# A Mamba layer with experts: GpSimd's products made 1024 columns wide, with three pairs of slots on each side

## The chip, the cores and the metric

The kernel runs on one core of a Trainium2 chip. The metric is device microseconds (us) of one execution. The names of the engines in the profile: PE is TensorE, PEld its weight loads, DVE is VectorE, ACT is ScalarE, POOL is GpSimd, SP is SyncE, which issues most DMAs.

## The reference, cut to what matters

Sixteen sequences of 128 tokens go through an embedding lookup, one Mamba block (model width 256, inner width 512, 16 states) and one layer of eight experts with the best two chosen per token. The change lies in the scan over the states:

```python
dt = softplus(dt @ W_dt + b_dt)                      # inner width 512
A = -jnp.exp(A_log)
deltaA = jnp.exp(dt[..., None] * A)
deltaBu = dt[..., None] * Bm[:, :, None, :] * xconv[..., None]
_, h = associative_scan(combine, (deltaA, deltaBu), axis=1)   # h[t] = deltaA[t]*h[t-1] + deltaBu[t]
y = jnp.einsum('bldn,bln->bld', h, Cm) + xconv * Dskip
y = y * silu(z)
out = jnp.einsum('bld,od->blo', y, W_out) + residual
```

After it come a layer norm, the router's logits (softmax, best two of eight), and the experts with their GELU.

## The kernel before, in words

The program has three stages: a front part (embedding, norms, first projection, convolution, time steps), the scan stage, and the expert stage. Of these the change touches the scan stage alone, from 194 us to about 596 us with its end.

The scan stage takes the sequences in NG = 4 groups of four. A group has 64 **tiles** (16 states n times four blocks d of 128 inner channels); a tile is 128 channels by 512 columns (four sequences of 128 tokens). There are 256 tiles, numbered u; v is the number within a group. For a tile:

- ACT scales the turned input dt*x by a column of B (`with_b`, line 676) and computes the decay exp(dt*A) (`decay_of`, line 682). In its order `with_b` is 8 tiles ahead and the decay 4 tiles ahead of the step number. The with_b of every fourth tile waits until PE has turned back all four tiles of the state before, which frees the buffer.
- PE turns the scaled input back into one of three PSUM banks (`turn_back`, line 1229, four transposes). At step u it does tile u+3, and waits until the scan of tile u has freed the bank.
- DVE scans the tile (line 927) from the decay in SBUF and the input in PSUM, into an h buffer.
- POOL multiplies h by a row of C that was spread over all partitions (`product`, line 497), from the h buffer into a g buffer.
- PE adds g, turned, into the y banks (`y_add`, line 1242, four transposes), Y_LAG = 2 tiles behind the step.

Between the tiles of group g stands the rest of group g-1, at positions v that a table at the top of the kernel gives: y is copied out of its four banks (`y_out`, half by ACT at line 687, half by DVE at line 932, position EVAC_AT), turned back (1262), gated (937), multiplied by W_out (`mix`, 1145) and normalised (`statistics` 944 and 947 on DVE; `root` 502 and 505 on POOL, the power -1/2 of the variance; `third_norm` 954 on DVE), copied (693), turned (1286), copied (`x2T_copy`, 698), multiplied by the router's weights (`logits`, 1145 with router_sb) and copied (703). Then POOL forms the next group's dt*x (`next_dtu`, 515), PE turns it (1220) and ACT copies it (`dtuT_copy`, 667). All of these share one PSUM bank, bank7, one after another.

Every engine carries out its instructions in the order written; semaphores make it wait for the others. PE's first y_add of a new group waits until both halves of y are out of the banks, and everything behind it on PE waits too. The scan of tile u waits for the product of tile u-4, which frees the h buffer (HSL = 4), and the product of tile u waits for the y_add of tile u-5 (GSL = 5).

Of the kernel before, what the change touches and what calls it, by code (L numbers as in the profile page):

```python
# [5 lines left out]
ALU = mybir.AluOpType  # L6
ACT = mybir.ActivationFunctionType
# [32 lines left out]
def tower_kernel(nc, ids, emb_w, ln_w, ln_b, w_in, conv_w, conv_b, w_xp, w_dt, b_dt, a_log, d_skip,  # L40
# [23 lines left out]
    HSL = 4  # L64
    GSL = 5
# [4 lines left out]
    Y_LAG = 2  # L70
# [3 lines left out]
    EVAC_AT = 2  # L74
    YT_AT = [4, 6, 8, 10]
    GATE_AT = [6, 8, 10, 12]
    MIX_FROM = [14, 28]
    STATS_AT = [24, 39]
    ROOT_AT = [24, 39]
    NORM_AT = [26, 41]  # L80
    H2_AT = [27, 42]
    SKIP_AT = [24, 25, 26, 27, 38, 39, 40, 41]
    X2T_AT = [43, 45]
    X2C_AT = [44, 46]
    LOGIT_AT, LOGC_AT = [47, 48], 49
    DTU_AT = [41, 43, 48, 50]
    DTT_AT = [51, 53, 55, 57]
    DTC_AT = [52, 54, 56, 58]
# [8 lines left out]
    with ctx:  # L97
# [41 lines left out]
        xt = sb("xt", [P, 2, C])  # L139
# [18 lines left out]
        def carve(*shape):  # L158
# [8 lines left out]
            elif len(shape) == 3:  # L167
# [31 lines left out]
        dtuT = carve(2, GT, DI)  # L199
# [13 lines left out]
        x2T = turn_sb.rearrange("p d w -> p (d w)")[:, GT * C:2 * GT * C]  # L213
# [200 lines left out]
        def _(pool):  # L414
# [93 lines left out]
            def next_dtu(g, d):  # L508
# [912 lines left out]
```

## Time and profile before

| | us |
|---|---|
| median of 3 runs | 934.22 (933.18 to 935.10) |
| profiled execution, whole | 933.45 |
| its span, first to last instruction | 931.5 |
| busy PE, PEld | 746.3, 633.2 |
| busy DVE, ACT, POOL | 557.0, 563.1, 520.8 |

"Busy" says when an engine had an instruction in work, and an average over the span mixes stages. In the scan stage POOL, DVE, ACT and PE all work most of the time, so what counts there is who waits for whom; in the expert stage, after about 600 us, PE is busy nearly always and the others a third of the time.

### The profile page before, as it was taken

How to read it: one execution, taken by the hardware profiler on the slowest of the kernel's cores; microseconds unless marked ns; L12 is line 12 of the kernel's file. 1: busy time of each engine (PE TensorE's matmuls, PEld its weight loads, DVE VectorE, ACT ScalarE, POOL GpSimd, SP SyncE). 2: the span in 40 equal slices, each digit the busy share in tenths (PEclk: the TensorE clock that was granted, in tenths of full speed). 3: DMA queues.
4: the chain of work that ended last, by engine and by line, in shares of the span. 5: the costliest groups of instructions: out<-in, count | busy, mean ns of one | idle time of the engine just before them, and what ended most of it. 6: DMA issues, size and time to landing. Idle time of an engine off the chain costs nothing.

```text
span 931.5 us, 15296 instructions
## 1 busy us (share of the span) xinstructions
PE 746.3 (80%) x4818; PEld 633.2 (68%) x4819; DVE 557.0 (60%) x924; ACT 563.1 (60%) x845; POOL 520.8 (56%) x434
## 2 busy tenths in 40 slices
PE   0787796078887998799879986348999999999993
PEld 0333342067676887688768874348999999999992
DVE  2838683579978997899789982462333333333331
ACT  0256856489988898889888970005444444444430
POOL 4405255569997999799979990001333333333331
PEclk9987987589998999999989996779999999999997
DMA  6110000101111113411441330606422222222223
GB/s 127 25 22 1 1 2 1 32 25 57 47 46 43 49 47 136 131 51 47 136 121 51 102 113 1 182 13 199 127 34 36 43 34 34 34 39 40 34 28 107
DMA packets 45868, 55.85 MB, mean 60 GB/s; under 512 B 15408, under 2 KB 33328, under 8 KB 45664
## 3 DMA queue, kind: packets, MB, share of 16 engines
q1 hardware_dynamic: 37568, 42.97, 15.2%
q0 software_dynamic: 8256, 12.33, 8.2%
q8 instruction: 24, 0.39, 0.2%
q14 instruction: 20, 0.16, 0.1%
HBM read 45.71 MB, written 11.67 MB: 62 GB/s over the span
## 4 chain that ended last, share of the span: by engine, by line
PE 55%; ACT 20%; DVE 11%; POOL 6%; issue 5%; DMA 1%; SPq 1%; POOLq 0%; DVEq 0%; ACTq 0%
PE bank L1145 40%; ACT arena L676 8%; ACT arena L682 7%; PE bank L1229 7%; PE bank L1242 5%; DVE hT L927 2%; DVE arena L858 2%; POOL arena L462 1%; PE bank L1351 1%; DVE h_own L927 1%; POOL rstdg L449 1%; PE bank L1262 1%; DMA router_sb<-in_router 1%; SPq L322 1%; DVE arena L937 1%
## 5 line engine op out<-in xcount | busy, mean ns | idle before, releaser
L676 ACT ACTIVATE arena<-arena 128x512 f32<-128x512 f32 x256 | 181.4, 711 | 33.2 <-PE bank L1229 31.2
L682 ACT ACTIVATE arena<-arena 128x508 f32<-128x508 f32 x256 | 179.9, 706 | 11.1 <-DVE arena L908 11.1
L1229 PE MATMUL bank<-ident,arena 128*128 128x128 f32 x1024 | 161.4, 282 | 21.3 <-ACT arena L676 10.9
L927 DVE TENSOR_TENSOR_SCAN hT<-arena,bank 128x512 f32<-128x512 f32 x128 | 152.2, 1207 | 16.3 <-PE bank L1229 7.9
L546 POOL DMA_INDIRECT sums<-yt,to_u x39 | 61.9, 1588 | 174.2 <-DVE from_u L1097 85.9
L1229 PEld LDWEIGHTS bank<-ident,arena 128*128 128x128 f32 x1024 | 122.6, 145 | 44.1 <-ACT arena L676 23.5
L1145 PEld LDWEIGHTS bank<-xT,arena 128*128 128x128 f32 x1248 | 146.9, 194 | 7.2 <-ACT arena L748 3.4
L1145 PE MATMUL bank<-xT,arena 128*128 128x128 f32 x1248 | 147.4, 277 | 4.7 <-ACT xT L743 4.7
L1104 DVE TENSOR_TENSOR bank<-bank,b1T 128x512 f32<-128x512 f32 x78 | 54.6, 700 | 82.4 <-PE bank L1145 82.4
L748 ACT ACTIVATE arena<-arena 128x2048 f32 x39 | 74.5, 1910 | 37.4 <-SPq L406 29.8
L927 DVE TENSOR_TENSOR_SCAN h_own<-arena,bank 128x512 f32<-128x512 f32 x64 | 77.4, 1209 | 7.3 <-ACT arena L682 3.2
L1116 DVE TENSOR_TENSOR yt<-bank,h_res 128x256 f32<-128x256 f32 x39 | 16.6, 425 | 107.2 <-PE bank L1145 107.2
L927 DVE TENSOR_TENSOR_SCAN arena<-arena,bank 128x512 f32<-128x512 f32 x64 | 77.2, 1207 | 5.7 <-ACT arena L682 4.6
L1145 PE MATMUL bank<-arena 128*128 128x256 f32 (+3 forms) x224 | 67.7, 432 | 14.8 <-DVE arena L1084 10.0
L1145 PE MATMUL bank<-arena,hT 128*128 x320 | 72.5, 380 | 1.1 <-DVE yt L1118 1.1
L1242 PE MATMUL bank<-ident,arena 128*128 128x128 f32 x408 | 63.8, 280 | 11.0 <-ACT arena L687 7.4
L534 POOL DMA_INDIRECT xt<-expert_in,from_u x39 | 38.7, 993 | 59.2 <-DVE from_u L1097 47.9
L1145 PE MATMUL bank<-arena,hact 128*128 x304 | 68.8, 379 | 0.0
L756 ACT ACTIVATE hT<-bank 128x512 f32<-128x512 f32 x40 | 23.9, 597 | 72.3 <-DVE bank L1104 72.3
L497 POOL TENSOR_TENSOR arena<-hT,c_bc 128x512 f32<-128x512 f32 x51 | 65.4, 1293 | 1.8 <-DVE hT L927 0.9
L756 ACT ACTIVATE hact<-bank 128x512 f32<-128x512 f32 x38 | 22.7, 597 | 70.3 <-DVE bank L1104 70.3
L1145 PEld LDWEIGHTS bank<-arena,hT 128*128 128x128 f32 x320 | 59.2, 190 | 8.7 <-issue 1.5
(184 smaller groups left out, 1297.5 us busy)
## 6 DMA issues: line engine op xcount, KB each, us to landing
c_bc<-c_rows SPq DMA_DIRECT2D x64, 256.0 KB, 3.2
arena<-in_w SPq DMA_DIRECT2D x16, 1024.0 KB, 7.0
expert_in<-hact SPq DMA_DIRECT2D x4, 512.0 KB, 4.4
sums<-h_res SPq DMA_DIRECT2D x4, 512.0 KB, 5.3
arena<-in_w_in SPq DMA_DIRECT2D x1, 1024.0 KB, 5.3
h_res<-in_b SPq DMA_DIRECT2D x1, 1024.0 KB, 10.4
xt<-expert_in,from_u POOLq DMA_INDIRECT x39, 2.8
sums<-yt,to_u POOLq DMA_INDIRECT x39, 3.8
```

The source lines that it names most:

```text
L497: nc.gpsimd.tensor_tensor(g_buf[u % GSL], h_buf[u % HSL], c_bc[:, q % CSL, :], ALU.mult).then_inc(s["g_ready"], 1)
L534: nc.gpsimd.indirect_dma_start(out=xt[:, k, :], out_offset=None, in_=x2_dram, in_offset=bass.IndirectOffsetOnAxis(ap=from_u[k][:, :], axis ...
L546: nc.gpsimd.indirect_dma_start(out=sum_dram, out_offset=bass.IndirectOffsetOnAxis(ap=to_u[k][:, :], axis=0), in_=yt[:, k, :], in_offset=No ...
L676: nc.scalar.activation(wT[:, q % WSL, j, :], dtuT[:, g % 2, j, :], ACT.Copy, scale=bT[:, j, q:q + 1]).then_inc(s["wT_ready"], 1)
L682: nc.scalar.activation(seqs(decay[u % ASL])[:, :, 1:L], seqs(dt_sb[:, g, d, :])[:, :, 1:L], ACT.Exp, scale=a_sb[:, d, n:n + 1]).then_inc(s ...
L748: nc.scalar.activation(w1_now[:, k, :, :], w1_sb[:, bass.ds(e, 1), :, :].rearrange("p a k h -> p (a k) h"), ACT.Copy).then_inc(s["w1_moved ...
L756: nc.scalar.activation(hid[k][:, bass.ts(b, BANK)], up_ps[b][:, :], ACT.Gelu_apprx_tanh).then_inc(s["hid_ready"], 1)
L927: nc.vector.tensor_tensor_scan(h_buf[u % HSL], decay[u % ASL], dbt_ps[u % DSL][:, :], 0.0, ALU.mult, ALU.add).then_inc(s["scan_ready"], 1)
L1104: nc.vector.tensor_tensor(up_ps[b][:, :].rearrange("p (k t) -> p k t", t=P), up_ps[b][:, :].rearrange("p (k t) -> p k t", t=P), b1T[:, bas ...
L1145: return nc.tensor.matmul(dst, lhsT, rhs, start=first, stop=last)
L1229: ins = nc.tensor.transpose(dbt_ps[u % DSL][:, bass.ts(j, P)], wT[:, q % WSL, j, bass.ts(d, P)], ident[:, :])
L1242: ins = nc.tensor.matmul(y_ps[j][:, bass.ts(d, P)], g_buf[u % GSL][:, bass.ts(j, P)], ident[:, :], start=(n == 0 and d == 0), stop=(n == N ...
```

## The change

Nothing of the arithmetic changes. What the code does differently:

- One POOL instruction multiplies two neighbouring tiles (1024 columns); the row of C is read for both through a view with a middle dimension of stride 0. 128 products stand where there were 256. A pair is begun when the scan of its second tile has ended.
- h and g have three pairs of slots each (HSL 4 to 6, GSL 5 to 6).
- y_add runs four tiles behind the step (Y_LAG 2 to 4), y is copied out at v = 4 (before at 2), and the other positions move.
- The turned inputs dtuT lie in one buffer, no longer in two by turns; x2T has a buffer of its own with half the size, so that the router's logits are done half by half: turn, copy, multiply, copy, and again.

```diff
-    HSL = 4
-    GSL = 5
+    HSL = 6
+    GSL = 6
-    Y_LAG = 2
+    Y_LAG = 4
...
-    EVAC_AT = 2
+    EVAC_AT = 4
...
-    ROOT_AT = [24, 39]
-    NORM_AT = [26, 41]
+    ROOT_AT = [26, 40]
+    NORM_AT = [28, 42]
...
-            def product(u):
+            def products(u):
                 q, d = u // ND, u % ND
                 if d == 0:
                     pool.wait_ge(c_in[q % CSL], 16 * (q // CSL) + 16)
-                pool.wait_ge(s["scan_ready"], u + 1)
+                pool.wait_ge(s["scan_ready"], u + 2)
                 if u >= GSL:
-                    pool.wait_ge(s["g_used"], u - GSL + 1)
-                nc.gpsimd.tensor_tensor(g_buf[u % GSL], h_buf[u % HSL], c_bc[:, q % CSL, :],
-                                        ALU.mult).then_inc(s["g_ready"], 1)
+                    pool.wait_ge(s["g_used"], u - GSL + 2)
+                nc.gpsimd.tensor_tensor(g_pair[u // 2 % 3], h_pair[u // 2 % 3], bc(c_bc[:, q % CSL, :], 1, 2, GW),
+                                        ALU.mult).then_inc(s["g_ready"], 2)
...
-                    product(g * STEP_TILES + v)
+                    if v % 2 == 0:
+                        products(g * STEP_TILES + v)
...
             def dtuT_copy(g, j, source):
                 act.wait_ge(s["dtu_turned"], g * GT + j + 1)
-                nc.scalar.activation(dtuT[:, g % 2, j, :], source, ACT.Copy).then_inc(s["dtuT_ready"], 1)
+                if g > 0:
+                    act.wait_ge(s["wT_ready"], GT * (NS * g - 1) + j + 1)
+                nc.scalar.activation(dtuT[:, j, :], source, ACT.Copy).then_inc(s["dtuT_ready"], 1)
...
-            x2T_copy(NG - 1, 0)
-            x2T_copy(NG - 1, 1)
-            logits_copy(NG - 1)
+            for half in range(2):
+                x2T_copy(NG - 1, half)
+                logits_copy(NG - 1, half)
...
             def logits(g, half):
-                if half == 0:
-                    pe.wait_ge(s["x2T_ready"], 2 * g + 2)
-                for j in (2 * half, 2 * half + 1):
+                pe.wait_ge(s["x2T_ready"], 2 * g + half + 1)
+                for j in range(2):
...
             for half in range(2):
                 turn(NG - 1, half)
-            for half in range(2):
                 logits(NG - 1, half)
```

POOL's order around the first root of the second group, before (varh and rstdh are the two instructions of `root`; the other rows are products):

```order
156 L497 TENSOR_TENSOR yt<-arena,c_bc 128x512 [waits g_used,scan_ready]
157 L497 TENSOR_TENSOR arena<-h_own,c_bc 128x512 [waits g_used,scan_ready]
158 L497 TENSOR_TENSOR arena<-hT,c_bc 128x512 [waits g_used,scan_ready,c_in1]
159 L502 TENSOR_SCALAR varh<-mvh 128x2 [waits var3_ready]
160 L505 TENSOR_TENSOR rstdh<-varh,power 128x2 [waits pool_chain]
161 L497 TENSOR_TENSOR g_own<-hT,c_bc 128x512 [waits g_used,scan_ready]
```

And the same place in the changed kernel:

```order
114 L499 TENSOR_TENSOR arena<-arena,c_bc 128x1024 [waits scan_ready,g_used,c_in1]
115 L499 TENSOR_TENSOR rows_sb<-hT,c_bc 128x1024 [waits g_used,scan_ready]
116 L504 TENSOR_SCALAR varh<-mvh 128x2 [waits var3_ready]
117 L507 TENSOR_TENSOR rstdh<-varh,power 128x2 [waits pool_chain]
118 L499 TENSOR_TENSOR g_own<-arena,c_bc 128x1024 [waits scan_ready,g_used,c_in2]
```

The product ahead of the root was that of tile v = 24 and is now that of the tiles 26 and 27.

DVE's order at that place, in the changed kernel (SCALAR_TENSOR_TENSOR is the scan; BN_STATS and BN_AGGR are `statistics`, TENSOR_SCALAR is `third_norm`):

```order
252 L930 SCALAR_TENSOR_TENSOR hT<-arena,bank4 128x512 [waits g_ready,dbt_ready,decay_ready]
253 L947 BN_STATS st<-bank7 128x6 [waits mix_ready]
254 L947 BN_STATS st<-bank7 128x6
255 L950 BN_AGGR mvh<-st 128x2 [waits dve_chain]
256 L950 BN_AGGR mvh<-st 128x2
257 L930 SCALAR_TENSOR_TENSOR hT<-arena,bank5 128x512 [waits g_ready,dbt_ready,decay_ready]
258 L930 SCALAR_TENSOR_TENSOR arena<-arena,bank6 128x512 [waits g_ready,dbt_ready,decay_ready]
259 L957 TENSOR_SCALAR hact<-bank7,mvh,rstdh 128x256 [waits rstd3_ready]
```

Row 252 is the scan of tile 26, rows 257 and 258 those of tiles 27 and 28. Before, two scans stood at this place too, those of tiles 25 and 26; the norm thus still comes two scans behind the statistics.

PE's order at the group boundary, before (L1229 is turn_back, L1242 y_add, L1262 the turning of y):

```order
334 L1229 MATMUL bank<-ident,arena 128x128 [waits scan_ready,wT_ready]
336 L1242 MATMUL bank<-ident,g_own 128x128 [waits g_ready,y23_out,y01_out]
338 L1229 MATMUL bank<-ident,arena 128x128 [waits scan_ready,wT_ready]
340 L1242 MATMUL bank<-ident,xt 128x128 [waits g_ready]
342 L1229 MATMUL bank<-ident,arena 128x128 [waits scan_ready,wT_ready]
344 L1242 MATMUL bank<-ident,yt 128x128 [waits g_ready]
346 L1262 MATMUL bank<-ident,arena 128x128 [waits dtuT_ready,y23_out,y01_out]
```

And in the changed kernel (the lines are three higher):

```order
338 L1232 MATMUL bank<-ident,arena 128x128 [waits scan_ready,wT_ready]
340 L1245 MATMUL bank<-ident,arena 128x128 [waits g_ready,y23_out,y01_out]
342 L1232 MATMUL bank<-ident,arena 128x128 [waits scan_ready,wT_ready]
344 L1245 MATMUL bank<-ident,arena 128x128 [waits g_ready]
346 L1265 MATMUL bank<-ident,arena 128x128 [waits dtuT_ready,y23_out,y01_out]
```

The first row is the turn_back of tile v = 5 before and of v = 7 now; the first turning of y stands one step earlier behind the blocked y_add.

## Rows read from the trace of the kernel before

**Rows 1.** Busy time by stretch, the four groups: name, us busy (instructions), clock, DMA.
```profile
194.00:282.00 88.00, 74.33 (x576) 64.64 (x575) 80.42 (x67) 82.32 (x135) 86.59 (x71) 0.97 0.16 49
282.00:376.60 94.60, 82.01 (x644) 74.80 (x643) 81.09 (x82) 84.91 (x140) 86.51 (x73) 0.96 0.21 67
376.60:470.20 93.60, 82.14 (x643) 75.24 (x642) 81.20 (x82) 84.70 (x141) 86.52 (x73) 0.96 0.31 92
470.20:558.50 88.30, 77.70 (x604) 70.36 (x602) 76.62 (x80) 74.69 (x124) 78.67 (x66) 0.96 0.31 99
```

**Rows 2.** POOL in order of time: start us, us, instruction, idle before.
```profile
195.41 1.27 POOL L497 TENSOR_TENSOR xt<-hT,c_bc 128x512 f32<-128x512 f32 x1 [13.13 <-DVE hT L927]
...
281.92 1.27 POOL L497 TENSOR_TENSOR yt<-arena,c_bc 128x512 f32<-128x512 f32 x1
...
317.71 0.23 POOL L502 TENSOR_SCALAR varh<-mvh 128x2 f32<-128x2 f32 x1 [0.71 <-DVE mvh L947]
318.03 0.72 POOL L505 TENSOR_TENSOR rstdh<-varh,power 128x2 f32<-128x2 f32 x1
318.81 1.28 POOL L497 TENSOR_TENSOR g_own<-hT,c_bc 128x512 f32<-128x512 f32 x1
```

**Rows 3.** ACT in order of time, first and second group, the idle times.
```profile
253.92 0.71 ACT L676 ACTIVATE arena<-arena 128x512 f32<-128x512 f32 x1
254.54 0.70 ACT L682 ACTIVATE arena<-arena 128x508 f32<-128x508 f32 x1
256.01 0.72 ACT L676 ACTIVATE arena<-arena 128x512 f32<-128x512 f32 x1 [0.77 <-PE bank L1229]
...
264.64 0.72 ACT L676 ACTIVATE arena<-arena 128x512 f32<-128x512 f32 x1 [3.63 <-PE bank L1229]
...
290.03 0.72 ACT L676 ACTIVATE arena<-arena 128x512 f32<-128x512 f32 x1 [2.54 <-PE bank L1229]
...
323.99 0.72 ACT L676 ACTIVATE arena<-arena 128x512 f32<-128x512 f32 x1 [1.50 <-PE bank L1229]
...
359.11 0.73 ACT L676 ACTIVATE arena<-arena 128x512 f32<-128x512 f32 x1 [2.45 <-PE bank L1229]
```

**Rows 4.** Waits of all engines, 192 to 560 us: total, times, longest.
```profile
ACT arena L676 <- PE bank L1229: 31.2, 37, 3.6
```

**Rows 5.** DVE in order of time, a boundary, then statistics and norm.
```profile
282.22 1.29 DVE L932 COPY arena<-bank 128x512 f32<-128x512 f32 x2 [0.54 <-PE bank L1242]
...
316.58 0.76 DVE L944 BATCH_NORM_STATS2 st<-bank 128x6 f32<-128x256 f32 x2 [2.21 <-PE bank L1145]
317.38 0.25 DVE L947 BATCH_NORM_AGGREGATE mvh<-st 128x2 f32<-128x6 f32 x2
317.54 1.19 DVE L927 TENSOR_TENSOR_SCAN hT<-arena,bank 128x512 f32<-128x512 f32 x1
318.65 1.19 DVE L927 TENSOR_TENSOR_SCAN arena<-arena,bank 128x512 f32<-128x512 f32 x1
319.76 0.97 DVE L954 TENSOR_SCALAR hact<-bank,mvh,rstdh 128x256 f32<-128x256 f32 x2
```

**Rows 6.** PE and ACT in order of time at the first boundary.
```profile
285.22 1.05 ACT L687 ACTIVATE arena<-bank 128x512 f32<-128x512 f32 x2
286.32 1.11 PE L1242 MATMUL bank<-ident,g_own 128*128 128x128 f32 x4 [3.70 <-ACT arena L687]
287.23 1.06 PE L1229 MATMUL bank<-ident,arena 128*128 128x128 f32 x4
288.08 1.06 PE L1242 MATMUL bank<-ident,xt 128*128 128x128 f32 x4
...
292.38 0.47 PEld L1229 LDWEIGHTS bank<-ident,arena 128*128 128x128 f32 x4
292.82 0.47 PEld L1242 LDWEIGHTS bank<-ident,arena 128*128 128x128 f32 x4
```

**Rows 7.** All engines in order of time, the last tile and the last logits.
```profile
556.27 1.28 POOL L497 TENSOR_TENSOR xt<-h_own,c_bc 128x512 f32<-128x512 f32 x1
557.61 0.81 PE L1242 MATMUL bank<-ident,xt 128*128 128x128 f32 x4 [0.56 <-POOL xt L497]
...
589.82 1.11 PE L1286 MATMUL bank<-ident,hact 128*128 128x128 f32 x4 [0.69 <-ACT arena L698]
590.97 0.60 ACT L698 ACTIVATE arena<-bank 128x512 f32<-128x512 f32 x1 [1.20 <-PE bank L1286]
591.62 3.78 PE L1145 MATMUL bank<-router_sb,arena 128*128 128x128 f32 x16 [0.69 <-ACT arena L698]
595.52 0.20 ACT L703 ACTIVATE lg<-bank 128x32 f32<-128x32 f32 x1 [3.96 <-PE bank L1145]
```

More of the change, by code:

```diff
@@ L73, in tower_kernel @@
     U = NG * STEP_TILES
-    EVAC_AT = 2
[L75 to L78, printed above, removed]
-    ROOT_AT = [24, 39]
-    NORM_AT = [26, 41]
[L81 to L88, printed above, removed]
+    EVAC_AT = 4
+    YT_AT = [5, 7, 9, 11]
+    GATE_AT = [7, 9, 11, 13]
+    MIX_FROM = [15, 29]
+    STATS_AT = [26, 40]
+    ROOT_AT = [26, 40]
+    NORM_AT = [28, 42]
+    H2_AT = [28, 43]
+    SKIP_AT = [25, 26, 27, 28, 39, 40, 41, 42]
+    X2T_AT = [44, 48]
+    X2C_AT = [45, 49]
+    LOGIT_AT = [46, 50]
+    LOGC_AT = [47, 51]
+    DTU_AT = [42, 44, 46, 48]
+    DTT_AT = [52, 54, 56, 57]
+    DTC_AT = [53, 55, 57, 58]
     assert L == P and PR == R + 2 * NS and TILES % 2 == 1 and ND == GT and GW == BANK
@@ L198, in tower_kernel @@
         at[0] = front_at
-        dtuT = carve(2, GT, DI)
+        dtuT = carve(GT, DI)
         wT = carve(WSL, GT, DI)
@@ L202, in tower_kernel @@
         turn_sb = carve(ND, GW)
-        h_arena = carve(GW)
+        h_arena = carve(4, GW)
         g_arena = carve(2, GW)
+        x2T = carve(BANK)
         decay = [decay_all[:, k, :] for k in range(ASL)]
-        h_buf = [hT[:, 0:GW], hT[:, GW:2 * GW], h_arena, h_own[:, :]]
-        g_buf = [xt[:, :, :].rearrange("p k c -> p (k c)"), yt[:, :, :].rearrange("p k c -> p (k c)"),
-                 g_arena[:, 0, :], g_arena[:, 1, :], g_own[:, :]]
+        h_pair = [hT[:, :].rearrange("p (k w) -> p k w", w=GW), h_arena[:, 0:2, :], h_arena[:, 2:4, :]]
+        g_pair = [rows_sb[:, :, :].rearrange("p k c -> p (k c)").rearrange("p (k w) -> p k w", w=GW), g_own[:, :, :],
+                  g_arena]
+        h_buf = [h_pair[k // 2][:, k % 2, :] for k in range(HSL)]
+        g_buf = [g_pair[k // 2][:, k % 2, :] for k in range(GSL)]
         dtu = yg = turn_sb
@@ L570, in _ @@
             chain = Chain(act, s["act_chain"])
-            for ahead in ("logits_read", "xconv_ready", "step_read", "xT_ready"):
+            for ahead in ("xconv_ready", "step_read", "xT_ready"):
                 act.sem_inc(s[ahead], 1)
@@ L675, in with_b @@
                     act.wait_ge(s["dtuT_ready"], g * GT + (GT if g == 0 else j + 1))
-                nc.scalar.activation(wT[:, q % WSL, j, :], dtuT[:, g % 2, j, :], ACT.Copy,
+                nc.scalar.activation(wT[:, q % WSL, j, :], dtuT[:, j, :], ACT.Copy,
                                      scale=bT[:, j, q:q + 1]).then_inc(s["wT_ready"], 1)
@@ L697, in x2T_copy, with logits_copy @@
                 act.wait_ge(s["x2_turned"], 2 * g + half + 1)
[L698 to L703 removed]
+                nc.scalar.activation(x2T, o_ps[:, :], ACT.Copy).then_inc(s["x2T_ready"], 1)
+            def logits_copy(g, half):
+                act.wait_ge(s["logits_ready"], 2 * g + half + 1)
+                i = g * GT + 2 * half
+                nc.scalar.activation(lg[:, i:i + 2, :], o_ps[:, 0:2 * P].rearrange("p (i e) -> p i e", e=P)[:, :, 0:E],
                                      ACT.Copy).then_inc(s["logits_read"], 1)
@@ L725, in _ @@
                         x2T_copy(g - 1, X2C_AT.index(v))
-                    if g > 0 and v == LOGC_AT:
-                        logits_copy(g - 1)
+                    if g > 0 and v in LOGC_AT:
+                        logits_copy(g - 1, LOGC_AT.index(v))
                     if g + 1 < NG and v in DTC_AT:
@@ L919, in first_dtu @@
                     dve.wait_ge(s["dtu_turned"], j + 1)
[L920 removed]
+                    nc.vector.tensor_copy(dtuT[:, j, :], y_ps[j][:, :]).then_inc(s["dtuT_ready"], 1)
             def scan_of(u):
@@ L1296, in logits @@
                                  c == 0, c == KC - 1)
-                if half == 1:
-                    ins.then_inc(s["logits_ready"], 1)
+                ins.then_inc(s["logits_ready"], 1)
             pe.wait_ge(s["dt_ready"], 1 + NG * ND // 2)
```

24 lines of the change are left out of this document (7 added, 17 removed).

## The prediction, made before the changed kernel ran

> **What bounds the kernel now.** I read the busy times by stretch first, then each engine in order of time, then the waits. The four groups take 88.0, 94.6, 93.6 and 88.3 us, and in them POOL is busy 86.6, 86.5, 86.5 and 78.7 us, more than any other engine [rows 1]. In the first group POOL never pauses: from 195.41 to 281.92 us it begins 71 instructions [rows 1, 2] (67 products and the four dt*x, all 512 wide), so 70 steps of 1.236 us. ACT is close behind: it begins an instruction every 0.61 us [rows 3], so two per tile are 1.22 us. The gap between the two is 0.016 us a tile, 4 us over 256 tiles. So a faster POOL alone brings little per tile; what it can bring is the time that ACT stands idle, 31.2 us in all, waiting for PE's turn_back [rows 4]. 1.2 us of that lies at the start of the stage, which leaves 30. I therefore keep the account on ACT: stage time = ACT's own work + ACT's waits.
>
> Where ACT waits [rows 3]: 0.77 + 3.63 = 4.4 us at the end of group 0, where POOL has put four dt*x of 1.24 us between its products and the scans stop for lack of a free h buffer; in groups 1 and 2 the same place costs 2.45 and a half more, call it 2.9. 1.5 us in each of groups 1 to 3 behind the statistics, where DVE waits 2.21 us for the end of mix [rows 5]. 2.54 us and some following small ones, 4.0 in all, at each of three boundaries: PE stands 3.70 us before the first y_add of the new group until ACT, which is late, has copied its half of y, and then runs at the lower clock (turn_back and y_add begin 0.85 us apart, against 0.44 us at 292.4) [rows 6]. The small rest is 1.4 us a group. Group 1: 2.9 + 1.5 + 4.0 + 1.4 = 9.8 us.
>
> **Pairs.** A row prices a product at 1.236 us from start to start, 1.29 us by itself in the median. None shows a 1024-wide one, nor a stride-0 dimension. Above: two singles, 2.47 us, nothing saved (the stride-0 view could cost on top, and I let that in up to 2.6). Below: one whole small instruction saved, 0.23 us as for the 2-column one [rows 2], 2.25 us. I take 2.30: the starts show 0.05 us of each instruction overlapped, so 0.17 to 0.18 of the 0.23 is saved. As a duration it is 2 x 1.29 - 0.23 = 2.36 us. Over 128 pairs that saves POOL 22 us, but the path at most what ACT waits for.
>
> What a pair ends at, by a page: the Trainium skill, GPSIMD Engine Reference, section 3.1, puts a two-input operation at about 2.5 cycles of 1.2 GHz per element plus a dispatch, so only the dispatch would be saved, and names 4497 ns for 2048 columns. An estimate from that figure and the row of 1.29 us is a slope of 2.09 ns a column and 2.36 us for 1024; if the dispatch were not there to save, the sum would be that of the first rival. No row here shows which.
>
> **dt*x (groups 0 to 2).** A window of eight tiles with the four dt*x costs POOL now 8 x 1.236 + 4.94 = 14.8 us, then 4 x 2.30 + 4.94 = 14.1, against ACT's 9.8 in group 0 and 11.8 with its copies later. A scan may run one to two tiles further ahead (six slots), some 2.5 us. Following the pairs through, scan 56 of group 0 comes 1.8 us late, about what ACT has in hand. So ACT's 4.4 us shrink to 0.3: **-4.1**. In groups 1 and 2 the 2.9 go too.
>
> **Statistics.** They stand at 26 behind a mix that ends at 24, before at 24 behind one that ended at 23. One step (1.2 us) more room: the 1.5 us go in groups 1 to 3, and with POOL no longer at its limit the small rest of 1.4 us as well.
>
> **The new wait: root behind a pair.** This is where the change takes back. Root now stands behind the product of tiles 26 and 27, which can't begin before scan 27 has ended. From there: pair 2.36 + root 1.10 (317.71 to 318.81 [rows 2]) = 3.4 us. DVE has one scan to do meanwhile (28, 1.11 us apart [rows 5]) and then waits 2.3 us for the norm. Before, root stood behind product 24 alone and the norm did not wait. Queued behind the norm on DVE: all scans; behind them turn_back, and behind that ACT's every fourth with_b. DVE falls back in one go by statistics 1.05, the wait 2.3 and the norm 0.97, 4.3 us. ACT has about 1.8 us in hand: where it sets the pace, scan u+4 starts when its step u ends, so step u begins two tiles (2.44 us) after scan u has ended, and its with_b needs only the turn_back behind that scan (0.6 us). Its copy of h behind the norm waits 0.6. Stepping through with these durations gives ACT a loss of 2.0 us at the first half. DVE (1.11 against 1.22 a tile) gets back only 0.9 us in the eight tiles until the second half (40), which so costs 2.6. Together **+4.6** for each of groups 1 to 3. Bounds: 0 if ACT's slack holds throughout, 2 x 4.3 = 8.6 if it has none.
>
> **Boundary.** Position, block and y_add move together by two tiles. ACT's y copies stand behind four more instructions, DVE again has three scans that it can do meanwhile, and then the gate waits for the same chain of turns at the low clock. By hand 3.5 us against 4.0: **-0.5** each. Bounds from -4.0 (no wait) to +3.7 (PE's own wait [rows 6] once more).
>
> **The sum.** Group 0: -4.1. Groups 1 and 2: -2.9 - 1.5 - 1.4 - 0.5 + 4.6 = -1.7 each, -3.4. Group 3, without dt*x: -1.5 - 1.4 - 0.5 + 4.6 = +1.2, of which 0.2 comes back as the last eight tiles have no with_b: +1.0. The drain: the last scan is now followed by a pair (2.36 us) and two y_adds, where product, y_add and copy took from 556.27 to 558.46 and began 1.05 us after the scan: 2.41 + 0.44 + 0.81 + 0.04 against 3.24 is +0.5, at the low clock +1.1: **+0.7**. The last logits: two turn-copy-multiply-copy rounds, with one copy of 0.2 and two handovers more and less overlap of the second turn [rows 7]: **+0.4**. The single dtuT buffer costs nothing: each of its waits is for a with_b at least two instructions earlier on ACT itself. The expert stage is untouched. Sum: -4.1 - 3.4 + 1.0 + 0.7 + 0.4 = -5.4 us. From the profiled execution, 933.45: **928.0 us**. That execution is 0.8 us below the median shown, 934.22, so 928 to 929 is the forecast for a median; I say 928.
>
> **The rivals.**
>
> *Slower: the pair saves too little, and POOL's idle time behind root counts.* If POOL stays the bound, each wait of DVE for root is followed by a norm (0.97) and a scan (1.19) in which POOL has no finished pair: 2.15 us idle, twice a group, 12.9 us in groups 1 to 3, while its 0.7 + 0.6 us beside the statistics (3.9 in all) go. With pairs of 2.47 us that makes +9.0, with drain and logits +10.1: 943.5 us. It decides from the pair: POOL's group is 32p + 4.94 + 2.2 + 4.3 + about 6 at the boundary, which passes today's 94.0 at p = 2.39 us from start to start. For it: a stride-0 view that no row prices. Against it: the 0.23 us of a 2-column instruction.
>
> *Much faster: the root wait is absorbed.* If ACT's slack takes up all of DVE's fall-back, three times 4.6 go: 928.0 - 13.8 = 914.2 us. For it: six h slots let POOL and DVE drift further apart than four did, and the turn_back of three tiles stands ready ahead of DVE. Against it: DVE is busy 81 of 94 us a group as it is [rows 1].
>
> *No difference: the clock of PE.* PE stood idle 3.70 us and then ran at half the granted rate for some 5 us [rows 6]. PE is busy 82 of 94.6 us in a middle group [rows 1]. If the six root waits drop the clock as well, each delays PE by 5 / 0.85 = 6 sets of four at 0.41 us more, 2.5 us; half of it on the path is 6 x 1.25 = +7.5: 935.5 us. Against it: in these waits PE still has y_adds to do, so its idle pieces are shorter than 3.70.
>
> *The change doesn't do what it says*: the order shows 1024-wide products at every place, so this is left at nothing.
>
> **How the numbers follow.** The forecast, with its own range of 922 to 932.3 us: 0.43. The much faster case, 908 to 922: 0.18. No difference or slightly above, 932.3 to 938: 0.23. The slower case, 938 to 948: 0.16. A measurement of this kernel can tell about 0.2%, 1.9 us, from no change, so faster is below 932.3 us, 0.43 + 0.18 = 0.61; of the third case 0.15 lies within 0.2% and 0.08 above it, so the same 0.15 and slower 0.24. The range that leaves out one in ten at each end is 916 to 941 us.
>
> **What the profile after would show.** The pair: products 2.30 us from start to start in a stretch without waits (at 2.39 or more the slower case holds). Group 0: no wait of ACT above 1 us near 256 to 265 us, and its end about 4 us earlier. The root: DVE waits about 2.3 us for POOL's rstdh before each of six norms; if these waits are missing, the step is wrong, and if they are there but ACT's wait after them is under 1 us, the second rival holds. Boundary: PE still waits about 4 us for ACT's copy of y. Statistics: the 2.21 us before them gone. The forecast falls if a middle group takes less than 90 or more than 94 us.

## The result and the profile after

The changed kernel takes 944.75 us in the median, against 933.54 us for the kernel before on the same chip (20 runs each): a ratio of 1.0114, with a 95% interval of 1.009 to 1.0138. It is slower by 11 us; the forecast was 928.0 us, 17 us less than it took. The 20 runs of the changed kernel fall into two groups, five at 934.9 to 938.0 us (granted clock of PE 0.913 to 0.917) and fifteen at 943.7 to 946.4 us (0.904 to 0.909), those of the kernel before into eight at 925.5 to 930.9 and twelve at 933.2 to 935.9 us, and both medians and both traces are of the slower groups. The profiled execution of the changed kernel took 946.26 us, span 944.5 us, clock 0.907 (before 933.45, 931.5 and 0.917).

Busy times of the page after, by engine: us, share of the span, instructions.

```profile
PE 751.5 (80%) x4818; PEld 639.7 (68%) x4819; DVE 557.2 (59%) x924; ACT 564.2 (60%) x849; POOL 503.0 (53%) x306
```

POOL is busy 17.8 us less than before, PE 5.2 us more, DVE and ACT about the same. So the work went down and the time went up; the difference can only lie in waits and in PE's clock. The stretches from one copy of y by DVE to the next (name, us, PE, PEld, DVE, ACT and POOL busy with their instructions, granted clock, DMA share, GB/s), to be held against [rows 1]:

```profile
280.63:377.43 96.80, 82.20 (x640) 74.91 (x640) 80.79 (x83) 85.07 (x141) 80.93 (x40) 0.96 0.20 65
377.43:476.07 98.64, 83.99 (x640) 77.09 (x640) 81.19 (x83) 85.05 (x141) 81.85 (x41) 0.93 0.27 86
476.07:569.27 93.20, 78.97 (x596) 73.09 (x596) 75.30 (x77) 72.98 (x120) 74.85 (x36) 0.92 0.29 95
```

The middle groups take 96.8 and 98.6 us, against 94.6 and 93.6. POOL is busy about 5 us less in each, and DVE and ACT are as long busy as before (within 0.4 us), so what grew is idle time on every one of these three. The clock fell from 0.96 to 0.93 and 0.92 in the last two stretches.

Then the waits of the stretch from 192 to 575 us (total us, times, longest us), to be held against [rows 4]:

```profile
ACT arena L679 <- PE bank L1232: 35.1, 32, 4.3
...
DVE hact L957 <- POOL rstdh L507: 15.4, 6, 2.8
...
PE bank L1245 <- ACT arena L690: 11.6, 3, 3.9
...
ACT h_res L696 <- DVE hact L957: 3.7, 3, 1.5
```

ACT's wait for PE's turn_back is 35.1 us where it was 31.2, and 3.7 us for its copy of h behind the norm come on top. The second row is the new wait that the prediction named: six times, 2.6 us in the mean. The end of the stage, y complete, moved by 10.8 us (558.46 to 569.27). Of these, ACT's waits are 7.6 and the longer drain (from the last scan to y complete) 1.3; the other 1.9 us are not assigned.

How one late root travels through the engines is seen in the timeline after, at the first root (start, us, instruction, idle before it and what released it):

```profile
313.60 0.76 DVE L947 BATCH_NORM_STATS2 st<-bank 128x6 f32<-128x256 f32 x2 [0.90 <-PE bank L1148]
...
315.67 1.20 DVE L930 TENSOR_TENSOR_SCAN arena<-arena,bank 128x512 f32<-128x512 f32 x1
...
315.89 2.37 POOL L499 TENSOR_TENSOR rows_sb<-hT,c_bc 128x1024 f32<-128x1024 f32 x1 [1.52 <-PE bank L1245]
...
318.66 0.72 POOL L507 TENSOR_TENSOR rstdh<-varh,power 128x2 f32<-128x2 f32 x1
...
319.41 0.99 DVE L957 TENSOR_SCALAR hact<-bank,mvh,rstdh 128x256 f32<-128x256 f32 x2 [2.54 <-POOL rstdh L507]
...
320.50 0.60 ACT L696 ACTIVATE h_res<-bank 128x512 f32<-128x512 f32 x1 [1.17 <-DVE hact L957]
...
321.68 0.63 PE L1232 MATMUL bank<-ident,arena 128*128 128x128 f32 x4 [2.83 <-DVE arena L930]
...
323.48 1.06 PE L1232 MATMUL bank<-ident,arena 128*128 128x128 f32 x4
...
324.33 1.06 PE L1245 MATMUL bank<-ident,rows_sb 128*128 128x128 f32 x4
...
327.94 0.72 ACT L679 ACTIVATE arena<-arena 128x512 f32<-128x512 f32 x1 [3.18 <-PE bank L1232]
...
346.48 0.72 ACT L679 ACTIVATE arena<-arena 128x512 f32<-128x512 f32 x1 [2.36 <-PE bank L1232]
```

The statistics are ready at 314.65, and from then 0.95 us of POOL's work would do for the norm. But POOL's next instruction in order is the pair, which begins at 315.89. DVE has finished its two scans at 316.87 and stands until 319.41. PE, whose next turn_back needs the scan behind the norm, stands 2.83 us. Its first sets of four still take 0.63 and 0.69 us; from 322.6 to 326.0 us a set takes 1.06 us and the next begins 0.85 us later, the pace of the lower clock (granted clock 0.50), where the higher one gives 0.44. ACT pays 1.17 + 3.18 us here and 2.36 us more at the second half: 6.7 us in this group, and 8.1 and 6.9 us in the next two.

The gaps of PE behind the six roots are alike in this trace, 2.78 to 3.12 us, but only four of them are followed by the lower clock: those of the three first roots and the last one. The second root of the first two groups leaves the clock up:

```profile
344.70 0.63 PE L1232 MATMUL bank<-ident,arena 128*128 128x128 f32 x4 [2.80 <-DVE arena L930]
...
347.15 0.60 PE L1232 MATMUL bank<-ident,arena 128*128 128x128 f32 x4
...
419.19 1.08 PE L1232 MATMUL bank<-ident,arena 128*128 128x128 f32 x4 [3.12 <-DVE hT L930]
```

What decides it, these runs don't show.

### The profile page after: what moved, and what is told of

The parts are those of the page before. It is cut to its first block and busy times, and to the rows that moved or that the text cites. A ratio compares the mean times of both kernels' runs of the same rounds, so it can differ in the third digit from the quotient of the medians.

```text
span 944.5 us, 15115 instructions
## 1 busy us (share of the span) xinstructions
PE 751.5 (80%) x4818; PEld 639.7 (68%) x4819; DVE 557.2 (59%) x924; ACT 564.2 (60%) x849; POOL 503.0 (53%) x306
## 5 line engine op out<-in xcount | busy, mean ns | idle before, releaser
L930 DVE TENSOR_TENSOR_SCAN arena<-arena,bank 128x512 f32<-128x512 f32 x170 | 200.1, 1207 | 11.0 <-PE bank L1232 2.8
L679 ACT ACTIVATE arena<-arena 128x512 f32<-128x512 f32 x256 | 181.4, 711 | 37.5 <-PE bank L1232 35.1
L1232 PE MATMUL bank<-ident,arena 128*128 128x128 f32 x1024 | 163.6, 285 | 34.4 <-DVE arena L930 15.2
L685 ACT ACTIVATE arena<-arena 128x508 f32<-128x508 f32 x256 | 179.8, 705 | 11.1 <-DVE arena L911 11.1
L1232 PEld LDWEIGHTS bank<-ident,arena 128*128 128x128 f32 x1024 | 125.2, 148 | 57.2 <-issue 29.8
L547 POOL DMA_INDIRECT sums<-rows_sb,to_u x39 | 61.9, 1587 | 174.5 <-DVE from_u L1100 86.2
L499 POOL TENSOR_TENSOR rows_sb<-hT,c_bc 128x1024 f32<-128x1024 f32 x43 | 102.1, 2374 | 30.2 <-DVE hT L930 17.6
L499 POOL TENSOR_TENSOR g_own<-arena,c_bc 128x1024 f32<-128x1024 f32 x43 | 102.1, 2373 | 15.8 <-PE bank L1245 8.2
L499 POOL TENSOR_TENSOR arena<-arena,c_bc 128x1024 f32<-128x1024 f32 x42 | 99.7, 2374 | 18.1 <-PE bank L1245 11.5
L930 DVE TENSOR_TENSOR_SCAN hT<-arena,bank 128x512 f32<-128x512 f32 x86 | 101.6, 1206 | 11.5 <-PE bank L1232 6.7
L1107 DVE TENSOR_TENSOR bank<-bank,b1T 128x512 f32<-128x512 f32 x78 | 54.6, 700 | 83.6 <-PE bank L1148 83.6
L1119 DVE TENSOR_TENSOR rows_sb<-bank,h_res 128x256 f32<-128x256 f32 x39 | 16.6, 425 | 107.4 <-PE bank L1148 107.4
L535 POOL DMA_INDIRECT rows_sb<-expert_in,from_u x39 | 38.7, 992 | 61.2 <-DVE from_u L1100 49.9
L759 ACT ACTIVATE hact<-bank 128x512 f32<-128x512 f32 x38 | 22.7, 597 | 70.3 <-DVE bank L1107 70.3
```

The source lines that it names most:

```text
L499: nc.gpsimd.tensor_tensor(g_pair[u // 2 % 3], h_pair[u // 2 % 3], bc(c_bc[:, q % CSL, :], 1, 2, GW), ALU.mult).then_inc(s["g_ready"], 2)
L535: nc.gpsimd.indirect_dma_start(out=xt[:, k, :], out_offset=None, in_=x2_dram, in_offset=bass.IndirectOffsetOnAxis(ap=from_u[k][:, :], axis ...
L547: nc.gpsimd.indirect_dma_start(out=sum_dram, out_offset=bass.IndirectOffsetOnAxis(ap=to_u[k][:, :], axis=0), in_=yt[:, k, :], in_offset=No ...
L679: nc.scalar.activation(wT[:, q % WSL, j, :], dtuT[:, j, :], ACT.Copy, scale=bT[:, j, q:q + 1]).then_inc(s["wT_ready"], 1)
L685: nc.scalar.activation(seqs(decay[u % ASL])[:, :, 1:L], seqs(dt_sb[:, g, d, :])[:, :, 1:L], ACT.Exp, scale=a_sb[:, d, n:n + 1]).then_inc(s ...
L759: nc.scalar.activation(hid[k][:, bass.ts(b, BANK)], up_ps[b][:, :], ACT.Gelu_apprx_tanh).then_inc(s["hid_ready"], 1)
```

## The experiments

Each kernel is timed against the kernel before (933.3, 933.2 and 932.8 us in the three sets of runs); "after" is the changed kernel, 944.75 us.

### The root ahead of the pair

e1_root_first is the changed kernel with only POOL's order altered, at two positions (v = 26 and 40):

```diff
-                    if v % 2 == 0:
-                        products(g * STEP_TILES + v)
                     if g > 0 and v in ROOT_AT:
                         root(g - 1, ROOT_AT.index(v))
...
+                    if v % 2 == 0:
+                        products(g * STEP_TILES + v)
```

> The changed kernel with root issued on GpSimd ahead of the pair of tiles 26 and 27 (and 40 and 41) instead of behind it; nothing else. Theory R (the wait for root is the loss): DVE's six waits of 2.5 to 2.8 us before the norm go below 0.3 us, PE no longer stands idle 2.8 to 3.1 us behind them, ACT's waits behind them (6.7, 8.1 and 6.9 us a group) fall to about 1 us a group, and the time falls by 17 to 20 us, to 0.990 to 0.995 of the kernel before. Rival W (the width of the product, or the slots, cost by themselves): the norm's waits go, but the time stays at 1.005 or more of the kernel before.

Measured: 921.16 us, ratio 0.986 (0.9817 to 0.9904), 23.6 us less than after. POOL in order of time, in this run:

```profile
314.17 0.23 POOL L504 TENSOR_SCALAR varh<-mvh 128x2 f32<-128x2 f32 x1 [0.37 <-DVE mvh L950]
314.48 0.72 POOL L507 TENSOR_TENSOR rstdh<-varh,power 128x2 f32<-128x2 f32 x1
315.32 2.38 POOL L499 TENSOR_TENSOR rows_sb<-hT,c_bc 128x1024 f32<-128x1024 f32 x1
```

The root takes the time in which POOL had nothing to do anyhow, the pair follows, and the norm starts at 316.21, straight behind DVE's second scan. ACT's wait for turn_back over the stage:

```profile
ACT arena L679 <- PE bank L1232: 16.9, 30, 3.6
```

35.1 + 3.7 fell to 16.9 us, so 21.9 us of ACT's waits go for 23.6 us of time. The order of two instructions on POOL, six times in the program, is worth more than twice the whole loss.

### Two products instead of a pair, the root still behind them

e2_single_products keeps slots, positions and order, and issues two products of 512 columns where the pair stood:

```diff
-                pool.wait_ge(s["scan_ready"], u + 2)
...
+                for w in (u, u + 1):
+                    pool.wait_ge(s["scan_ready"], w + 1)
...
+                    nc.gpsimd.tensor_tensor(g_buf[w % GSL], h_buf[w % HSL], c_bc[:, q % CSL, :],
+                                            ALU.mult).then_inc(s["g_ready"], 1)
```

> The changed kernel with each pair done as two products of 512 columns, each waiting for its own scan; slots, positions and y's lag as in the changed kernel. Theory R: root still stands behind product 27, which starts with the end of scan 27: 1.24 + 1.10 us less one scan of 1.11 leaves a wait of 1.2 us at each norm instead of 2.5, so ACT's waits behind root shrink to 2 to 3 us a group, while the idle time of ACT at the four dt*x comes back (about 4 us in group 0): 0.998 to 1.006 of the kernel before. Rival W: the whole loss goes, 0.995 or less.

Measured: 931.75 us, ratio 0.9974 (0.9956 to 0.9993), 13.0 us less than after. The norm's wait at the first root, and the six over the stage:

```profile
319.58 0.99 DVE L958 TENSOR_SCALAR hact<-bank,mvh,rstdh 128x256 f32<-128x256 f32 x2 [1.40 <-POOL rstdh L508]
```

```profile
DVE hact L958 <- POOL rstdh L508: 8.2, 6, 1.7
```

A first single product starts when its own scan has ended, without the second one's, so the root is 1.1 us earlier. That alone halves the six waits and turns the loss into a small gain. The waits at the four dt*x, which were expected back with some 4 us in group 0, did not come back: ACT waits 0.71 us for a turn_back there, as in after, and 1.0 us for its copies of dt*x.

### The kernel before, with a root two positions late

e3_before_late_root puts the same fault into the kernel before, with nothing else of the change:

```diff
-    ROOT_AT = [24, 39]
+    ROOT_AT = [26, 41]
```

> The kernel before with only the positions of root moved from 24 and 39 to 26 and 41, where the norm stands, so that root is behind one product more and the norm waits for it; no wide product, no new slots. Theory R: product 1.24 + root 1.10 us put a wait of about 2.3 us before each of six norms, DVE and behind it PE stop, PE's clock falls, and the kernel before becomes 12 to 20 us slower: 1.013 to 1.021. Rival W: DVE catches up, at most 1.004.

Measured: 959.41 us, ratio 1.0264 (1.0215 to 1.0314): 26 us slower, more than expected. The first root in order of time, DVE and PE, and ACT's wait behind the second:

```profile
324.04 0.99 DVE L954 TENSOR_SCALAR hact<-bank,mvh,rstdh 128x256 f32<-128x256 f32 x2 [2.63 <-POOL rstdh L505]
...
326.31 0.63 PE L1229 MATMUL bank<-ident,arena 128*128 128x128 f32 x4 [3.03 <-DVE h_own L927]
...
354.42 0.72 ACT L676 ACTIVATE arena<-arena 128x512 f32<-128x512 f32 x1 [4.76 <-PE bank L1229]
```

The same chain: a norm wait of 2.63 us, PE idle 3.03 us behind it, ACT up to 4.76 us. Six such waits (15.5 us in all) cost 26 us; ACT's wait for turn_back goes from 31.2 to 49.4 us, and 4.5 us before its copy of h are new, together 22.7 of the 26 us. At this first root the clock stays up (0.63 us a set); at the second, with a gap of 2.85 us, it falls, and there ACT waits the 4.76 us. So a late root does this by itself, without wide products or new slots.

### ACT's copies of y earlier

The boundary's wait was in both kernels. e4_act_copies_y_earlier moves only ACT's half of the copies in the changed kernel, from v = 4 to v = 2 of ACT's own order:

```diff
-                    if g > 0 and v == EVAC_AT:
+                    if g > 0 and v == 2:
                         y_out(g - 1, 0)
```

> The changed kernel with ACT's two copies of y at position 2 of ACT's own order (DVE's stay at 4). ACT stands about two steps behind PE there, so the copies come some 2.4 us earlier, PE's wait before the first y_add of a group falls from 3.9 to about 1.5 us and its clock stays up: theory B (the boundary costs too) expects 2 to 3.5 us less at each of three boundaries, 6 to 10 us in all, 1.001 to 1.006 of the kernel before. Rival: the last y_add comes no earlier, ACT waits for it instead, and the time stays at 1.009 to 1.014.

Measured: 927.02 us, ratio 0.9942 (0.9913 to 0.997), 17.7 us less than after, far more than expected. The first boundary after and in this run:

```profile
284.14 1.05 ACT L690 ACTIVATE arena<-bank 128x512 f32<-128x512 f32 x2
...
285.25 1.11 PE L1245 MATMUL bank<-ident,arena 128*128 128x128 f32 x4 [3.87 <-ACT arena L690]
...
291.39 0.72 ACT L679 ACTIVATE arena<-arena 128x512 f32<-128x512 f32 x1 [2.53 <-PE bank L1232]
```

```profile
281.06 1.05 ACT L690 ACTIVATE arena<-bank 128x512 f32<-128x512 f32 x2
...
282.17 0.66 PE L1245 MATMUL bank<-ident,arena 128*128 128x128 f32 x4 [1.43 <-ACT arena L690]
```

ACT's loop runs behind the other engines there: its own v = 4 comes at 284.14, 3.5 us after DVE's copies at 280.63. With the copies at v = 2, PE waits 1.43 us instead of 3.87, its next four take 0.66 us instead of 1.11, so the clock has stayed up, and ACT's waits at the boundary (3.2 + 3.8 + 4.0 = 11.0 us) are gone. The norm waits are as long as in after (2.5 to 2.8 us each), but ACT pays less for them: 1.17 + 1.51 + 2.82 = 5.5 us in the first group against 6.7, and 16.7 us against 21.7 over all three. The gaps of PE behind the first roots are as long as in after (2.83, 3.12 and 2.77 us), yet the granted clock is 1.00 in the 4 us behind them, and 0.60 to 0.62 in the 3 to 4 us behind the second ones. So 5 us of this gain lie at the roots, where nothing was moved. The waits of ACT account for 15.5 of the 17.7 us (38.8 to 19.6 + 3.7); the rest I can't place.

The same in the kernel before, e6_before_act_copies_earlier (ACT's copies at v = 0 where they stood at 2):

> The kernel before with ACT's two copies of y at position 0 of ACT's order instead of 2; nothing else. PE's wait of 3.7 us before the first y_add of a group should fall to about 1.3 us and its clock stay up. Theory B (the boundary is a cost of both kernels): 2 to 4 us less at each of three boundaries, 0.987 to 0.994. Rival: GpSimd sets the pace of this kernel, so the time comes back as other waits, 0.997 to 1.002.

Measured: 923.61 us, ratio 0.99 (0.988 to 0.992), so some 10 us (9.6) were to be had in the kernel before as well. PE's wait for the copies went from 11.1 us to:

```profile
PE bank L1242 <- ACT arena L687: 3.8, 3, 1.3
```

### Both together, and how far the copies go

e5_both has the edits of e1 and of e4.

> The changed kernel with both: root ahead of the pair, and ACT's two copies of y at position 2 of its order. If the two losses are independent, the gains against the changed kernel add: e1 took 23.6 us off 944.75 and e4 17.7. Theory R+B: 903 to 908 us at a before of 933.3, 0.968 to 0.973. Rival L (both waits met the same limit, so that only the larger counts): 0.980 to 0.987. What the clock of PE shows tells why: with both waits gone it should stay at 1.00 from 200 to 540 us outside the dt*x place at 260 us.

Measured: 909.49 us, ratio 0.9744 (0.9727 to 0.976). It is the fastest of all, 24 us below the kernel before. The gains of 23.6 and 17.7 us add up to 35.3 and not to 41.3, which lies between the two cases expected. e4's gain holds 5 us at the roots, which e1 removes as well; that covers most of the difference. Its stretches from copy to copy of y:

```profile
278.66:365.84 87.18, 80.50 (x640) 73.77 (x640) 80.37 (x82) 84.83 (x141) 81.86 (x41) 0.98 0.23 73
365.84:452.15 86.31, 79.43 (x640) 72.09 (x640) 80.11 (x83) 84.61 (x141) 81.94 (x41) 1.00 0.32 99
452.15:533.53 81.38, 74.06 (x596) 67.30 (x596) 74.10 (x77) 72.52 (x120) 74.79 (x36) 1.00 0.34 109
```

```profile
ACT arena L679 <- PE bank L1232: 6.4, 23, 1.3
```

The groups are 9.6, 12.3 and 11.8 us shorter than after. ACT's busy time is the same, and its wait for PE is 6.4 us. In the two middle groups ACT is busy 84.8 of 87.2 and 84.6 of 86.3 us: there it is now the bound.

e8_copies_at_1 is e5 with ACT's copies one position earlier still, at 1:

> e5 with ACT's copies of y one position earlier still, at 1. If PE's last y_add of the group is then not done, ACT waits for it about 1 us at each boundary, and this is 0 to 3 us slower than e5; if ACT stands far enough behind PE, PE's remaining wait of 1.4 us falls to 0.2 us and this is 1 to 3 us faster than e5.

Measured: 912.24 us, ratio 0.9774 (0.9758 to 0.979), 2.7 us slower than e5. PE's wait for the copies did fall, from 4.3 to 1.9 us over the three boundaries, as the faster of the two cases had it, and the time still rose; the last group alone, with its drain, is 2.2 us longer (83.6 against 81.4). Position 2 is the better of the two, for a reason that is not shown.

### What the width gives, once nothing waits for the root

e7_root_first_single_products is e1 with two products of 512 columns, the root ahead of both:

> The changed kernel with root ahead of the products of tiles 26 and 27, and each pair done as two products of 512 columns. It differs from e1 only by the width of the product, so it prices the width where nothing waits for root: 128 times 2 x 1.236 - 2.33 = 0.14 us is 18 us of GpSimd's time. Theory P (ACT is the bound as soon as GpSimd is a little faster): e1 is 4 to 8 us faster than this one, which so comes at 0.990 to 0.995. Rival S (the slots and y's lag bring the gain, the width none): 0.984 to 0.988, as e1.

Measured: 921.94 us, ratio 0.9885 (0.9868 to 0.9903), against 921.16 for e1. The groups take 89.8 and 90.3 us against 89.9 and 90.4, so the wide product of e1, with which POOL is busy 16.8 us less over the program, saves nothing in them. It is ahead by 1.1 us up to the first copy of y (84.13 against 85.19 us from ACT's first with_b behind a turn_back, at 195.94 and 195.42), and loses 1.6 us at the end: with single products the copy of y begins 3.45 us after the last scan, with pairs 5.04, as the last scan is followed by a pair.

e10_both_single_products does the same to e5:

> e5 (root first, ACT's y copies at 2) with two products of 512 columns for each pair. In e1 and e7 the width made no difference, with the boundary wait still there. Theory S expects the same here, 0.972 to 0.978, since ACT sets the pace and the wide product gives 1 to 2 us back at the drain. Rival P (the width counts once the boundary no longer covers it): 0.979 to 0.984.

Measured: 910.91 us, ratio 0.9775 (0.974 to 0.981), against 909.49 for e5: the same within the uncertainty of such a comparison (the runs are 909.66 to 912.28 and 908.38 to 910.2 us). POOL is busy 503.1 us in e5 and 519.2 in e10. These 16 us bring 2.0 us up to the first copy of y and nothing behind it, where ACT is the bound and POOL waits.

### The slots with the early positions

e11_slots_alone is the changed kernel with single products, the lag of 2 and the positions of the kernel before up to the norm and its copy. The root stands ahead of product 24 (in the kernel before behind it). The single dtuT buffer, the halved logits and the positions of logits and dt*x (42, 44, 46 and 48, before 41, 43, 48 and 50) stay as in the changed kernel, so it is not the slots by themselves.

```diff
-    Y_LAG = 4
+    Y_LAG = 2
...
-    EVAC_AT = 4
+    EVAC_AT = 2
...
-    ROOT_AT = [26, 40]
-    NORM_AT = [28, 42]
+    ROOT_AT = [24, 39]
+    NORM_AT = [26, 41]
```

> Six slots each way with single products, but y's lag (2) and the positions of the rest of the group as in the kernel before, root with the product ahead of it first (24 and 39). Of the changed kernel this keeps the slots, the one dtuT buffer and the halved logits. Theory S1 (the slots take the dt*x wait away): ACT's waits at the four dt*x (4.4 us in group 0, 2.9 in groups 1 and 2) go, those behind the statistics (1.5 us a group) stay: 0.988 to 0.993. Rival S2 (the longer lag of y brings the gain): 0.997 to 1.002.

Measured: 926.11 us, ratio 0.9919 (0.9893 to 0.9945). ACT's wait fell from 31.2 to 21.6 us:

```profile
261.27 0.72 ACT L680 ACTIVATE arena<-arena 128x512 f32<-128x512 f32 x1 [1.98 <-PE bank L1233]
...
320.14 0.72 ACT L680 ACTIVATE arena<-arena 128x512 f32<-128x512 f32 x1 [1.49 <-PE bank L1233]
...
353.51 0.72 ACT L680 ACTIVATE arena<-arena 128x512 f32<-128x512 f32 x1 [1.13 <-PE bank L1233]
```

```profile
ACT arena L680 <- PE bank L1233: 21.6, 34, 2.0
```

The wait behind the statistics stands as in [rows 3] (1.50 us before, 1.49 now), so it is the positions that remove it. The waits at the dt*x shrink but do not go: 2.3 us in group 0, where they were 4.4, and 1.13 in groups 1 and 2, where they were 2.9. The rest of the 9.6 us lies mostly at the boundaries (11.2 us before, 7.9 here). The number is the one expected of the slots, the waits are that only in part, and whether the slots or the positions of the four dt*x shorten them was not tried apart.

### The clock, by itself

e9_zero_matmuls_in_the_gap adds work and takes none away: ten products of a row of zeros into a y bank (their sum adds zero) on PE, one step behind each norm position, where PE would stand and wait for DVE. The late root stays.

```diff
+                    if g > 0 and v in (NORM_AT[0] + 1, NORM_AT[1] + 1):
+                        for k in range(10):
+                            nc.tensor.matmul(y_ps[0][:, 0:P], zero_row[:, 0:P], ident[:, :],
+                                             start=False, stop=False, skip_group_check=True)
```

> The changed kernel with ten extra matmuls of a zero tile added into a y bank (they add nothing) on PE at the steps after each norm, ahead of the turn_back that waits for the scan behind root: PE is busy for about 2.2 of the 2.8 to 3.1 us in which it stands idle. It does nothing else, and the wait of DVE for root stays at 2.5 us. Theory C (half of the loss behind root is PE's clock, which falls after the idle time): the clock stays at 1.00 there, ACT's waits behind root fall from 6.7 to 8.1 us a group to 4.5 to 5.5, and the time to 935 to 939, 1.002 to 1.006. Rival (the clock is no cost of its own): 944 to 947 or more, as the matmuls only add work.

Measured: 938.04 us, ratio 1.0058 (1.0038 to 1.0078), 6.7 us less than after. PE at the first root in this run:

```profile
319.13 2.40 PE L1311 MATMUL bank<-ident,zero_row 128*128 128x128 f32 x20
...
322.13 0.63 PE L1232 MATMUL bank<-ident,arena 128*128 128x128 f32 x4 [0.60 <-DVE arena L930]
...
323.46 0.60 PE L1232 MATMUL bank<-ident,arena 128*128 128x128 f32 x4
```

PE in three stretches around the roots (stretch, us, busy with instructions, granted clock, DMA share, GB/s), first after, then e9:

```profile
315.00:345.00 30.00, 24.36 (x186) 0.94 0.12 36
405.00:430.00 25.00, 21.89 (x154) 0.86 0.14 44
505.00:545.00 40.00, 34.43 (x258) 0.91 0.21 69
```

```profile
315.00:345.00 30.00, 28.78 (x239) 1.00 0.10 36
405.00:430.00 25.00, 24.11 (x196) 1.00 0.18 47
505.00:545.00 40.00, 37.88 (x317) 1.00 0.28 82
```

DVE's norm waits are unchanged (15.4 us), but with the gaps filled the clock stays at its higher level (2.4 GHz) at all six roots, and four transposes take 0.60 us where they took 1.06. ACT's wait for turn_back falls from 35.1 to 27.8 us. Behind the roots ACT now loses 15.3 us instead of 21.7 (5.0, 5.3 and 5.0 a group), so 6.4 us of the root's price were the clock; another 0.9 us go at the second and third boundary. The medians differ by 6.7 us, with whatever the zeros themselves cost taken off. All eight runs of e9 took 935.4 to 938.5 us; of the twenty of after only five did. The Trainium skill, TensorE: Matmul & The Clock Gate, Part 1, says that the throttled clock is the default and that activity releases it; by that rule work without use in a gap keeps the clock up, and e9 agrees, with 1.00 in all three stretches.

## Why the prediction missed, step by step

**Right.** *The pair:* starts at 196.56 and 198.89, 2.33 us apart, 2.37 us by itself; 2.30 and 2.36 were said. The two first pairs:

```profile
196.56 2.37 POOL L499 TENSOR_TENSOR rows_sb<-hT,c_bc 128x1024 f32<-128x1024 f32 x1 [14.28 <-DVE hT L930]
198.89 2.36 POOL L499 TENSOR_TENSOR g_own<-arena,c_bc 128x1024 f32<-128x1024 f32 x1
```

From start to start it took less than the 2.39 us at which the slower rival was to decide, so that rival (943.5 us) names nearly the measured time by luck, for another mechanism: its price was POOL at its limit, and e7 shows the middle groups unmoved by POOL's pace. *Group 0:* DVE's copy of y is at 280.63 instead of 282.22, and two tiles (2.44 us) further on in the work, which is -4.0; -4.1 was said. *dt*x in groups 1 and 2:* gone (at most 0.17 us left). *Statistics:* the 2.21 us before them fell to 0.90 us, and ACT's 1.5 us behind them are gone. *Boundary:* PE waits 3.87 us, and ACT 3.2, 3.8 and 4.0 us, where 3.5 was said. *That the root behind the pair makes DVE wait about 2.3 us before six norms:* 2.5 to 2.8 us, six times.

**Wrong: the price of the root, "together +4.6 for each of groups 1 to 3".** ACT lost 6.7, 8.1 and 6.9 us there, 21.7 in place of 13.8. Two errors are in that term. First, I stepped DVE's delay through to ACT with PE's transposes at the higher clock, and set the falling clock aside as a rival at 0.23, because PE would "still have y_adds to do". The trace after shows PE idle 2.83 us and then at 0.85 us a set. With the clock held up (e9) ACT loses 15.3 us, so the stepping at the higher clock was short by only 1.5 us, and the clock makes the other 6.4 of the 7.9. That is close to the +7.5 us I had worked out for it, but by another count: I had priced six falls at 1.25 us each, and the trace has four falls, behind which e9 saves ACT 1.7, 2.8, 1.4 and 0.5 us. The two belonged in one sum, and only the other misses below bring the time from that rival's 935.5 us to the measured one. Second, the y_adds can't fill PE's gap: they stand behind the waiting turn_back in PE's own order. The pair that ended at 318.26 us was there to be added, but its y_add (324.33) comes after the turn_back (321.68), which needs the scan behind the norm (0.99 + 1.19 us more).

**Wrong: "the small rest of 1.4 us a group" goes.** Waits of 0.23 to 0.27 us remain at every fourth with_b during mix. There PE does turn_back, y_add and a part of mix for each tile and begins the next one 1.31 us later, against ACT's 1.22; that is PE's own pace, and the waits are also there in e1, e5 and e7. I had put it down to POOL without reading whose work stood before it. Three groups: 4.2 us.

**Smaller.** The drain took 1.3 us more, not 0.7, and the stretch from there to the logits 0.5, near the 0.4 said for the logits alone. The end after the last scan is a pair and two blocked sets:

```profile
565.34 2.34 POOL L499 TENSOR_TENSOR g_own<-arena,c_bc 128x1024 f32<-128x1024 f32 x1
...
567.74 1.50 PE L1245 MATMUL bank<-ident,g_own 128*128 128x128 f32 x8 [1.21 <-POOL g_own L499]
...
569.27 1.29 DVE L935 COPY arena<-bank 128x512 f32<-128x512 f32 x2 [4.55 <-PE bank L1245]
```

**The account closed.** Forecast and profiled execution are 946.26 - 928.0 = 18.3 us apart. Root 7.9, small rest 4.2, boundary 0.5, drain 0.6 and the last logits 0.1 make 13.3. Another 1.7 us lie in the expert stage, which the change doesn't touch (335.75 us before, 337.43 after, 336.0 in e1 and 336.4 in e5); what makes it differ I don't know. The 3.3 us left are spread over the groups and not assigned: ACT's many short waits, and steps in which its own work runs a little longer.

**What the experiments add to the account.** Undone one by one, the change is a gain and a fault, and the late copies of y are a fault of both kernels. With the slots and the early positions it is -7 us (e11). With the later positions and a root that is not behind a product it is -12 us (e1, e7). The root behind the pair takes 23.6 us back (after against e1), and in the kernel before a late root costs 26 us (e3). The width gives 1 to 2 us in the first group and as much is lost behind it (e1 and e7, e5 and e10), and it lengthens the wait of whatever stands behind it (e2 against after, 13 us). The forecast's "much faster" case of 914.2 us assumed that the root's wait would be absorbed; with the wait truly gone (e1) the time is 921.2. Of these 7 us the small rest that stayed is 4.2 and the longer drain 1.1 (1.8 in e1, where 0.7 was said). Open are: what decides whether the clock falls behind a gap, the expert stage's 1.7 us, the part of e4's gain that ACT's waits don't show (2 us), and what makes e8 slower than e5.

## What to carry to other kernels

When an instruction on an in-order queue is made wider, look first at what short instruction stands behind it and who waits for that: here 0.95 us of root behind a 2.37 us product made three engines stand, while issuing it ahead used time in which its engine was idle anyway. Where a delay reaches TensorE as a gap of some 3 us, put the lower clock behind it into the same sum, not into a rival, with a bound for the gaps it does not follow: here it followed four of six, and cost 6.4 us. And ask of each small wait that is to vanish whose pace makes it; a saving on an engine that isn't the bound (16.8 us of POOL's time between e7 and e1) may be worth nothing.

## What the runs showed of the hardware

- A GpSimd product of two 128x1024 fp32 operands, one of them through a view with a stride of 0, took 2.37 us by itself and 2.33 us from start to start; two of 512 columns take 2.47 us from start to start, so the merge saves 0.14 us. The whole lies below two single ones, which leaves no visible cost of the stride of 0. The prediction's estimate of 2.36 us, from the figure of 4497 ns in the Trainium skill, GPSIMD Engine Reference, section 3.1, and a row of this case, agrees with the trace. That section puts the two-input operation at about 2.6 cycles an element; the prediction's 2.5 is the slope of its estimate (2.09 ns).
- Ten matmuls with zero data (20 records, 2.40 us) in each of six gaps of PE made the kernel 6.7 us faster, although they compute nothing.
- The length of a gap of PE did not decide what the clock did behind it. In after a gap of 2.83 us was followed by sets of four transposes 0.85 us apart for 3.4 us, and two of 2.80 us were not; in e4 gaps of 2.83, 3.12 and 2.77 us were not followed by the lower clock, and neither was one of 1.43 us at its boundary.
